# Scan phase of a language-model tower: decays in two PSUM buffers, GpSimd's products at steps 3 to 11, silu of z at step 17, 128 plus 64 output rows

## The chip, the cores and the metric

The kernel runs on one core of a Trainium2 chip. The metric is the device time of one execution in microseconds; the median of three runs of the kernel before is 3302.11 us (3300.88 to 3305.76).

## What is computed

The input is 32 sequences of 256 token ids; the model width is 192. A tower of five parts runs on them: a token embedding with a trace memory, an attention whose weights depend on positions only, a feed-forward net with mixed weights, the part called here phase C, and a mixture of eight experts with two chosen per token. The change lies in phase C, which is, per sequence of L tokens:

```python
xn = _layernorm(x, norm1_w, norm1_b)
x_gcn = xn @ gcn_w + gcn_b + conv1d(xn, conv_w, 7 taps) + conv_b      # 192 -> 192, "graph"
xm, z = split(xn @ m_in_w)                                            # 384 + 384 channels
xm = silu(causal_conv(xm, 4 taps))
dt, Bm, Cm = split(xm @ m_xproj_w)                                    # 12 + 16 + 16
dt = softplus(dt @ m_dt_w + m_dt_b)
# scan over tokens, 384 channels x 16 states
h[t] = exp(dt[t] * A) * h[t-1] + dt[t] * Bm[t] * xm[t]
y = sum_over_states(h * Cm) + m_D * xm
x_mamba = (y * silu(z)) @ m_out_w                                     # 384 -> 192, "mamba"
gate = sigmoid(x_gcn @ gate_gcn_w + gate_gcn_b + x_mamba @ gate_mamba_w + gate_mamba_b)
fused = gate * x_gcn + (1.0 - gate) * x_mamba
out = _layernorm(fused @ out_w + out_b + residual, norm2_w, norm2_b)
```

All of it is in float32.

## The kernel before

Tokens are worked on in 16 blocks of 512 (`BT`), which are two sequences of 256 (`SPB` = 2). Phase C is a software pipeline over the blocks. Each engine has a body for block i (`body_pe`, `body_act`, `body_dve`, `body_gp`, `body_sp`) that goes through 24 steps k (`STEPS`); at given steps it also does a piece of the front of block i+1 (norm, transposes, input convolution, projections, softplus) or of the back of block i-1 (mamba, gate, output, second norm). The engines are tied together by semaphores only (`Event`); each engine's queue runs strictly in the order in which the body writes it.

One step is one group of 128 (channel, state) rows for both halves of a tile, 1024 columns of 256 tokens. Its chain is:

- GpSimd (`dbx_step`, L825) builds the scan's input, u times B, in one of six SBUF buffers `hb`, three steps ahead; it needs the state sum of six steps earlier, which frees the buffer.
- ScalarE (`decay`, L1538) writes exp(dt * A) into a decay buffer, two steps ahead; four activations of 255 columns. The first column of each sequence must be zero and is reset (L1516) where a scan wrote over it.
- VectorE (`scan_dve`, L1998) runs the scan, in place in the decay buffer, or, for a step in `ON_POOL`, from the decay buffer into `hb`.
- The product with C is VectorE's (`product_dve`, L2006), or GpSimd's for the steps in `ON_POOL` (`hc_gp_step`, L830), which then reads and writes SBUF only.
- TensorE (`state_sum`, L1321) adds the four states of a row group: four products of 128 x 32 weights over 256 columns, each into its own 32 PSUM partitions.

Decay buffers: `decay_home(k)` gives PSUM banks 0 and 1 or 2 and 3 in turn, and for the steps in `SPARE` (13 and 16) an SBUF buffer `spare`, part of `front_rows`. A decay waits for the last reader of its buffer: the scan where the step's product is GpSimd's, else VectorE's product. Only because `spare` overlaps the rows of u does `u_gp` wait for scan 16.

PSUM banks 5, 6 and 7 serve everything else. The z projection (`z_proj`, L1231 and L1233) uses 5, 6 and 6; `z_act` (L1602) copies it out, waiting for the gating of the block before (`yz_gp`, L839), and `z_silu_act` (L1613) takes the silu at step 11, in one table group with the silu of xm (L1608) and the tanh of the gate (L1657). The graph (`gcn`, L1263), mamba (`mamba_out`, L1284) and gate (`gate_pe`, L1297) products each make their 192 output rows as two times 96 rows of 512 columns in bank 7. A graph half is 11 accumulated products; three of its 22 (`GCN_TAIL`) run in steps 0 and 1 of the next block. Copies out of bank 7 are `gcn_act` (L1637), `mo_act` (L1644), `gate_act` (L1652). GpSimd then does the fusion in three operations on 96 x 1024 (L846, L851, L853), `out_pe` (L1307) the output product, with the bias as a 97th row of ones, and `out_dve` (L1949) adds the residual. `x_proj`, `low_act` (L1619), `dt_proj` (L1247), `softplus_act` (L1626 to L1631), `dt_dve` (L1933) and `u_gp` (L863, L867) make dt and u of the next block; SyncE's queue stores them and loads them back, spread (L563).

```python
                ahead = k + DA_AHEAD
                if ahead < STEPS:
                    if ahead not in SPARE:
                        decay(act, i, ahead)
                    if ahead + 1 in SPARE:
                        decay(act, i, ahead + 1)
                elif front:
                    decay(act, i + 1, ahead - STEPS)
```

## Time and profile before

| quantity | value |
|---|---|
| median of 3 runs | 3302.11 us (3300.88 to 3305.76) |
| the profiled execution | 3307.8 us |
| its span | 3305.8 us |
| scan phase (first scan to end of the last) | 768.6 to 2367.4 us |
| TensorE busy | 2786.7 us (84%) |
| GpSimd busy | 1962.9 us (59%) |
| VectorE busy | 1842.2 us (56%) |
| ScalarE busy | 1559.2 us (47%) |
| granted TensorE clock, mean | 0.889 |

The shares are over the whole span; only those of the scan phase bear on the change. "PE" is TensorE, "PEld" its weight loads, "DVE" VectorE, "ACT" ScalarE, "POOL" GpSimd, "SP" SyncE. A float32 product on TensorE is two instructions in these rows. The granted clock is 1.00 at 2.4 GHz and 0.50 at 1.2 GHz. In the timeline the columns are start and duration in us, then engine, line, operation, output and inputs with shapes, how many were merged, and in brackets the idle time of the engine before it with what ended it.

### The profile page before, as it was taken

How to read it: one execution, taken by the hardware profiler on the slowest of the kernel's cores; microseconds unless marked ns; L12 is line 12 of the kernel's file. 1: busy time of each engine (PE TensorE's matmuls, PEld its weight loads, DVE VectorE, ACT ScalarE, POOL GpSimd, SP SyncE). 2: the span in 40 equal slices, each digit the busy share in tenths (PEclk: the TensorE clock that was granted, in tenths of full speed). 3: DMA queues.
4: the chain of work that ended last, by engine and by line, in shares of the span. 5: the costliest groups of instructions: out<-in, count | busy, mean ns of one | idle time of the engine just before them, and what ended most of it. 6: DMA issues, size and time to landing. Idle time of an engine off the chain costs nothing. (4 is left out here: it accounts for less than half of the span.)

```text
span 3305.8 us, 48900 instructions
## 1 busy us (share of the span) xinstructions
PE 2786.7 (84%) x13980; PEld 1708.9 (52%) x13981; DVE 1842.2 (56%) x2959; ACT 1559.2 (47%) x3453; POOL 1962.9 (59%) x1095
## 2 busy tenths in 40 slices
PE   3679999966888888888888888888656599999998
PEld 3557777732232332333323323322245499999998
DVE  2322222316888888888888888889667511111111
ACT  1212233226667667676676666766433233333332
POOL 5401111107899998899889988899548533333333
PEclk9859999987988989988989889898855599999999
DMA  4310000003333322333323323223033477777675
GB/s 119 105 26 15 9 14 14 10 15 123 109 110 109 109 86 86 104 102 109 101 75 106 109 96 109 92 82 118 17 120 100 127 162 163 162 162 163 163 163 115
DMA packets 169122, 320.32 MB, mean 97 GB/s; under 512 B 27716, under 2 KB 108189, under 8 KB 168774
## 3 DMA queue, kind: packets, MB, share of 16 engines
q1 hardware_dynamic: 140230, 286.95, 28.7%
q0 software_dynamic: 28800, 32.40, 5.3%
q8 instruction: 27, 0.44, 0.1%
q14 instruction: 65, 0.53, 0.0%
HBM read 247.28 MB, written 59.49 MB: 93 GB/s over the span
## 5 line engine op out<-in xcount | busy, mean ns | idle before, releaser
L825 POOL TENSOR_TENSOR arena<-arena 128x1024 f32<-128x1024 f32 x336 | 823.0, 2467 | 23.3 <-DMA arena<-u_scratch 18.7
L1998 DVE TENSOR_TENSOR_SCAN ps<-ps,arena 128x1024 f32<-128x1024 f32 x320 | 731.9, 2287 | 166.7 <-ACT ps L1538 150.4
L1538 ACT ACTIVATE ps<-arena,nega 128x255 f32<-128x255 f32 x1408 | 581.9, 459 | 10.1 <-DVE arena L1998 7.4
L755 POOL DMA_INDIRECT out_dram<-arena x136 | 212.0, 1559 | 466.6 <-DMA out_dram<-arena 232.2
L1321 PE MATMUL ps<-arena,fold 128*32 128x256 f32 x3072 | 267.0, 428 | 195.2 <-DVE arena L2006 102.8
L2006 DVE TENSOR_TENSOR arena<-ps,arena 128x1024 f32<-128x1024 f32 x320 | 391.3, 1223 | 10.1
L1263 PE MATMUL ps<-arena,wconv 128*96 128x512 f32 (+1 forms) x704 | 390.2, 685 | 1.7 <-ACT arena L1627 1.7
L1007 PE MATMUL ps<-arena 96*128 96x128 f32 x3264 | 389.8, 276 | 0.0
L1007 PEld LDWEIGHTS ps<-arena 96*128 96x128 f32 x3264 | 385.6, 193 | 0.0
L1473 ACT ACTIVATE arena<-ps 128x768 f32<-128x768 f32 x136 | 110.3, 811 | 455.0 <-PE ps L1007 455.0
L1321 PEld LDWEIGHTS ps<-arena,fold 128*32 128x32 f32 x3072 | 64.9, 113 | 484.0 <-DVE arena L2006 240.5
L1023 PE MATMUL ps<-arena 128*128 x1632 | 287.4, 326 | 0.0
L1217 PE MATMUL ps<-arena,wcx 128*128 128x512 f32 x576 | 272.4, 610 | 6.7 <-ACT arena L1594 3.4
L1023 PEld LDWEIGHTS ps<-arena 128*128 128x128 f32 x1632 | 261.8, 190 | 0.0
L776 POOL TENSOR_TENSOR arena<-arena,exps_half 128x4 f32<-128x4 f32 x32 | 32.4, 1012 | 384.7 <-DVE arena L1881 384.7
L2044 DVE TENSOR_SCALAR arena<-ps,arena 128x192 f32<-128x192 f32 x136 | 56.8, 418 | 337.9 <-PE ps L1023 337.8
L1263 PEld LDWEIGHTS ps<-arena,wconv 128*96 128x96 f32 (+1 forms) x704 | 116.8, 185 | 224.5 <-issue 224.4
L1516 ACT ACTIVATE ps<-arena 128x4 f32<-128x4 f32 x320 | 53.7, 168 | 302.6 <-DVE arena L2006 301.9
L1217 PEld LDWEIGHTS ps<-arena,wcx 128*128 128x128 f32 x576 | 105.1, 191 | 145.7 <-issue 128.0
L1159 PE MATMUL ps<-arena 96*128 96x512 f32 x384 | 170.0, 592 | 1.1 <-ACT arena L1491 1.1
L1897 DVE TENSOR_TENSOR arena<-arena,ps 128x768 f32<-128x768 f32 x16 | 15.3, 954 | 277.5 <-PE ps L1137 277.5
L830 POOL TENSOR_TENSOR arena<-arena 128x1024 f32<-128x1024 f32 x64 | 150.1, 2345 | 32.6 <-DVE arena L1998 32.6
(267 smaller groups left out, 4347.9 us busy)
## 6 DMA issues: line engine op xcount, KB each, us to landing
arena<-w_dram SPq DMA_DIRECT2D x136, 576.0 KB, 4.6
arena<-dt_scratch SPq DMA_DIRECT2D x96, 512.0 KB, 3.8
arena<-u_scratch SPq DMA_DIRECT2D x96, 512.0 KB, 5.1
arena<-bc_scratch SPq DMA_DIRECT2D x120, 256.0 KB, 3.7
arena<-slots_scratch SPq DMA_DIRECT2D x136, 97.0 KB, 3.3
dt_scratch<-arena SPq DMA_DIRECT2D x96, 128.0 KB
u_scratch<-arena SPq DMA_DIRECT2D x96, 128.0 KB
out_dram<-H SPq DMA_DIRECT2D x16, 384.0 KB, 2.6
```

Of the source, the lines that this page charges most:

```text
L755: gp.indirect_dma_start(out=out, out_offset=bass.IndirectOffsetOnAxis(ap=tok_s[j], axis=0), in_=ys[j], in_offset=None, compute_op=ALU.add) ...
L825: nc.gpsimd.tensor_tensor(quarters(hb[k % HRING]), quarters(ub[q % 2]), state_row(Bb[j][m], k), ALU.mult)\
L830: nc.gpsimd.tensor_tensor(quarters(hb[k % HRING]), quarters(hb[k % HRING]), state_row(Cb[j][k % GROUPS], k), ALU.mult)\
L1007: last = nc.tensor.matmul(ps[:, 2 * j + f // 3, (f % 3) * P:(f % 3 + 1) * P], w, xT[j][:, k, :], start=(k == 0), stop=(k == KT - 1))
L1023: ins = nc.tensor.matmul(ps[:, 5 + h, 0:D], hTs[h][:, f, :], w, start=(f == 0), stop=(f == FT - 1))
L1159: last = nc.tensor.matmul(ps[:, 6 + f % 2, :], w0[:, k, f * P:(f + 1) * P], x2T[:, k, :], start=(k == 0), stop=(k == KT - 1))
L1217: last = nc.tensor.matmul(ps[:, 5 + f, :], wcx[:, r, f * P:(f + 1) * P], xnT[j][0:P, k, :, tap:tap + SEQ], start=(r == 0), stop=(r == CTAP ...
L1263: last = nc.tensor.matmul(ps[0:KP, 7, :], wconv[0:rows, r, m * KP:(m + 1) * KP], xnT[j][0:rows, k, :, tap:tap + SEQ], start=(r == 0), stop ...
L1321: last = nc.tensor.matmul(ps[32 * s:32 * s + 32, 4, t0:t0 + SEQ], fold[:, :], quarter(hb[k % HRING], s), start=(m == 0), stop=(m == GROUPS ...
L1538: last = nc.scalar.activation(quarter(buf, s)[:, 1:SEQ], quarter(dtb[q % 2], s)[:, 1:SEQ], ACT.Exp, scale=nega[:, c:c + 1])
L1998: V.tensor_tensor_scan(out=buf if k in ON_POOL else da, data0=da, data1=buf, initial=0.0, op0=ALU.mult, op1=ALU.add).then_inc(scan.sem, 1)
L2006: V.tensor_tensor(quarters(hb[k % HRING]), quarters(decay_buf(k)), state_row(Cb[j][k % GROUPS], k), ALU.mult).then_inc(hc.sem, 1)
```

## The change

- `ON_POOL` is (3, 5, 8, 11) instead of (5, 8, 13, 16). `SPARE` is gone: `decay_home(k)` is `2 * (k % 2)`, so all decays lie in PSUM. ScalarE still makes decay k+2 at step k. `u_gp` no longer waits for a scan.
- The z projection uses banks 5, 6, 7. Its third product now waits for both graph copies of the block before and for the softplus reads of bank 7. `z_act` for it moves from step 0 to 1, the second graph copy from step 1 to 0. `mamba_out` waits for that z copy.
- All 22 graph products are in steps 16 to 23 (`GCN_AT`); none are left for the next block. The state sum of step 23 comes behind the graph products of that step, not before them.
- The silu of z moves from step 11 to 17, followed by a load of the exp and log table; the copy of the low rows (`low_act`) moves from the end of step 11 to step 12, behind decay 14.
- Graph, mamba and gate make 128 rows of 512 columns (m = 0), then 64 rows (m = 1) as two products of 256 columns, one per sequence, the first into PSUM partitions 0 to 63 and the second into 64 to 127. `xg`, `xmb` and `gate` become 128 x 768. The gate's second input part has 64 rows per sequence at partitions 0 or 64; between its two halves TensorE waits for its own earlier products (`gt_rows`). The output product is three products per 128 tokens (bias row, 128 rows, 64 rows) instead of two.
- The weights of gate and output are loaded in that layout: 11 more DMAs in the first group, one more in the second.

The core of the diff:

```diff
-ON_POOL = (5, 8, 13, 16)
-SPARE = (13, 16)
-GCN_AT = {16: 4, 17: 1, 18: 4, 19: 2, 21: 2, 22: 3, 23: 3}
-GCN_TAIL = 19
+ON_POOL = (3, 5, 8, 11)
+GCN_AT = {16: 4, 17: 2, 18: 3, 19: 2, 20: 1, 21: 2, 22: 4, 23: 4}
 def decay_home(k):
-    return 4 if k in SPARE else 2 * (sum(n not in SPARE for n in range(k)) % 2)
+    return 2 * (k % 2)
...
-        spare = front_rows[:, 4:6, :]
...
-        xg = carve(KP, KT, BT)
-        xmb = carve(KP + 1, KT, BT)
+        xg = carve(P, BT + SEQ)
+        xmb = carve(P, BT + SEQ)
...
         def u_gp(gp, i, j, f):
             if f < 2:
                 gp.wait_ge(dt_kept.sem, dt_kept.at(i, f + 1))
                 gp.wait_ge(stored[f].sem, stored[f].at(i - 1))
-                gp.wait_ge(scan.sem, scan.at(i - 1, SPARE[-1] + 1))
...
         def z_proj(pe, i, j, f):
...
             elif f == 2:
-                pe.wait_ge(z_kept.sem, z_kept.at(i, 2))
-            bank = (5, 6, 6)[f]
+                pe.wait_ge(gcn_kept.sem, gcn_kept.at(i - 1))
+                pe.wait_ge(sp_relu.sem, sp_relu.at(i))
+                pe.wait_ge(sp_abs.sem, sp_abs.at(i))
+            bank = 5 + f
...
         def gcn(pe, i, j, a, b, front=True):
...
-                last = nc.tensor.matmul(ps[0:KP, 7, :], wconv[0:rows, r, m * KP:(m + 1) * KP],
-                                        xnT[j][0:rows, k, :, tap:tap + SEQ], start=(r == 0), stop=(r == CPROD - 1))
+                flags = dict(start=(r == 0), stop=(r == CPROD - 1))
+                if m == 0:
+                    last = nc.tensor.matmul(ps[:, 7, :], wconv[0:rows, r, 0:P], xnT[j][0:rows, k, :, tap:tap + SEQ],
+                                            **flags)
+                else:
+                    for h in range(SPB):
+                        last = nc.tensor.matmul(ps[LOW * h:LOW * (h + 1), 7, 0:SEQ], wconv[0:rows, r, P:D],
+                                                xnT[j][0:rows, k, h, tap:tap + SEQ], **flags)
...
         def mamba_out(pe, i, j, m, more=True):
             if m == 0:
+                if more:
+                    pe.wait_ge(z_kept.sem, z_kept.at(i + 1))
...
         def gate_pe(pe, i, m):
...
+            ops = ((wgg, xg), (wgm, xmb))
+            if m == 0:
+                for h, (w, x) in enumerate(ops):
+                    if h == 1:
+                        last.then_inc(gt_rows.sem, 1)
+                        pe.wait_ge(gt_rows.sem, gt_rows.at(i))
+                    nc.tensor.matmul(ps[:, 7, :], w[:, 0, 0:P], x[:, part(0)], start=(h == 0), stop=False)
+                    for n, (w, x) in enumerate(ops):
+                        last = nc.tensor.matmul(ps[:, 7, cols(h)], w[half(h), 1, 0:P], x[half(h), part(1)],
+                                                start=False, stop=(h == 1 and n == 1))
+            else:
+                for n, (w, x) in enumerate(ops):
+                    for h in range(SPB):
+                        nc.tensor.matmul(ps[half(h), 7, 0:SEQ], w[:, 0, P:D], x[:, cols(h)], start=(n == 0), stop=False)
+                    for h in range(SPB):
+                        last = nc.tensor.matmul(ps[half(h), 7, 0:SEQ], w[half(h), 1, P:D], x[half(h), part(1)],
+                                                start=False, stop=(n == 1))
...
         def body_pe(pe, i, j, front=True, back=True, front2=True):
             for k in range(STEPS):
-                last_of_tile = k % (2 * GROUPS) == 2 * GROUPS - 1
+                last_of_tile = k in (7, 15)
...
-                    if k == 0:
-                        gcn(pe, i - 1, 1 - j, GCN_TAIL, GCN_TAIL + 1)
-                    if k == 1:
-                        gcn(pe, i - 1, 1 - j, GCN_TAIL + 1, 2 * CPROD)
...
         def body_act(act, i, j, front=True, back=True, front2=True):
             for k in range(STEPS):
-                ahead = k + DA_AHEAD
-                if ahead < STEPS:
-                    if ahead not in SPARE:
-                        decay(act, i, ahead)
-                    if ahead + 1 in SPARE:
-                        decay(act, i, ahead + 1)
-                elif front:
-                    decay(act, i + 1, ahead - STEPS)
-                if k == 0:
+                for n in range(STEPS):
+                    if decay_before(n) == k:
+                        if n > k:
+                            decay(act, i, n)
+                        elif front:
+                            decay(act, i + 1, n)
+                if back and k == 0:
+                    gcn_act(act, i - 1, 1)
+                if k == 1:
                     z_act(act, i, 2)
                 if front and k == 0:
                     xn_act(act, i + 1, 1 - j, range(TPB))
-                if back and k == 1:
-                    gcn_act(act, i - 1, 1)
...
                 if k == 11:
                     if front:
                         xm_silu_act(act, i + 1, 1 - j)
-                    z_silu_act(act, i)
                     if back:
                         tanh_act(act, i - 1)
                     exp_ln_table(act)
-                    if front:
-                        low_act(act, i + 1)
+                if front and k == 12:
+                    low_act(act, i + 1)
+                if k == 17:
+                    z_silu_act(act, i)
+                    exp_ln_table(act)
```

## Rows read from the trace of the kernel before

**Rows 1.** Windows of block 4: length, busy of PE, PEld, DVE, ACT, POOL, clock, DMA.

```profile
1155.70:1257.50 101.80, 88.84 (x348) 32.09 (x348) 86.35 (x70) 69.31 (x168) 92.50 (x43) 0.90 0.30 99
```

**Rows 2.** Timeline of VectorE: starts of blocks 1, 4 and 15, and block 4.

```profile
854.00 2.29 DVE L1998 TENSOR_TENSOR_SCAN ps<-ps,arena 128x1024 f32<-128x1024 f32 x1
...
1155.66 2.30 DVE L1998 TENSOR_TENSOR_SCAN ps<-ps,arena 128x1024 f32<-128x1024 f32 x1
...
1170.90 2.30 DVE L1998 TENSOR_TENSOR_SCAN ps<-ps,arena 128x1024 f32<-128x1024 f32 x1 [4.25 <-ACT ps L1538]
...
1174.37 2.29 DVE L1998 TENSOR_TENSOR_SCAN ps<-ps,arena 128x1024 f32<-128x1024 f32 x1
...
1194.74 2.30 DVE L1998 TENSOR_TENSOR_SCAN ps<-ps,arena 128x1024 f32<-128x1024 f32 x1 [1.41 <-ACT ps L1538]
...
1212.78 2.30 DVE L1998 TENSOR_TENSOR_SCAN ps<-ps,arena 128x1024 f32<-128x1024 f32 x1 [4.29 <-ACT ps L1538]
...
1219.71 2.54 DVE L1998 TENSOR_TENSOR_SCAN arena<-arena 128x1024 f32<-128x1024 f32 x1
...
1224.03 1.29 DVE L1933 SCALAR_TENSOR_TENSOR arena<-ps,arena 128x512 f32<-128x512 f32 x2 [1.14 <-ACT arena L1631]
...
1225.75 2.30 DVE L1998 TENSOR_TENSOR_SCAN ps<-ps,arena 128x1024 f32<-128x1024 f32 x1 [0.43 <-ACT ps L1538]
...
2270.24 2.30 DVE L1998 TENSOR_TENSOR_SCAN ps<-ps,arena 128x1024 f32<-128x1024 f32 x1
```

**Rows 3.** Waits of the scan phase: us in total, times, longest.

```profile
DVE ps L1998 <- ACT ps L1538: 150.4, 57, 4.3
...
DVE arena L1949 <- PE ps L1307: 30.6, 12, 6.9
```

**Rows 4.** Groups of the scan phase by shape: busy us, mean ns | idle before.

```profile
L1998 DVE TENSOR_TENSOR_SCAN ps<-ps,arena 128x1024 f32<-128x1024 f32 x320 | 731.9, 2287 | 166.7 <-ACT ps L1538 150.4 <-POOL arena L825 16.0
...
L1998 DVE TENSOR_TENSOR_SCAN arena<-arena 128x1024 f32<-128x1024 f32 x32 | 112.3, 3508 | 0.0
```

**Rows 5.** Timeline of ScalarE in block 4.

```profile
1165.47 0.60 ACT L1602 ACTIVATE arena<-ps 128x512 f32<-128x512 f32 x1 [3.95 <-POOL arena L839]
...
1203.23 1.28 ACT L1608 ACT_TABLE_LOAD   x1
...
1204.52 1.27 ACT L1608 ACTIVATE arena<-ps,vc 128x512 f32<-128x512 f32 x2
...
1206.70 1.47 ACT L1613 ACTIVATE arena<-arena 128x1536 f32<-128x1536 f32 x1
...
1238.36 0.18 ACT L1516 ACTIVATE ps<-arena 128x4 f32<-128x4 f32 x1 [7.25 <-DVE arena L2006]
```

**Rows 6.** Timeline of GpSimd around the start of block 4.

```profile
1153.99 1.81 POOL L808 TENSOR_TENSOR arena<-arena,wo 128x768 f32<-128x768 f32 x1 [1.60 <-ACT arena L1672]
...
1167.70 6.99 POOL L825 TENSOR_TENSOR arena<-arena 128x1024 f32<-128x1024 f32 x3
```

**Rows 7.** Timeline of TensorE in block 4.

```profile
1175.11 0.64 PE L1321 MATMUL ps<-arena,fold 128*32 128x256 f32 x8
...
1190.48 1.88 PE L1297 MATMUL ps<-arena,wgm 96*96 96x512 f32 x4
...
1213.00 0.64 PE L1321 MATMUL ps<-arena,fold 128*32 128x256 f32 x8 [2.80 <-POOL arena L830]
...
1213.57 5.43 PE L1247 MATMUL ps<-PT,wz_wdt 13*128 13x512 f32 x6
```

**Rows 8.** Windows of the dt products of block 4, columns as in rows 1.

```profile
1213.50:1219.00 5.50, 5.50 (x14) 1.85 (x14) 5.43 (x4) 3.53 (x10) 5.42 (x3) 0.51 0.35 110
```

**Rows 9.** Timeline of TensorE behind the last scan.

```profile
2369.24 5.56 PE L1263 MATMUL ps<-arena,wconv 128*96 128x512 f32 x12
```

**Rows 10.** Timeline of SyncE's queue: last of the weight loads, next transfer.

```profile
176.60 1.29 SPq L654 DMA_DIRECT2D nega<-A_log_dram  x2
...
206.75 0.75 SPq L547 DMA_DIRECT2D arena<-arena  x1
```

More of the change, by code:

```diff
@@ L96, in decay_before @@
     return n
-assert (STEPS - len(SPARE)) % 2 == 0 and set(SPARE) <= set(ON_POOL)
 def nth(steps, name):
@@ L649, in _ @@
             sp.dma_start(fold[:, :], d["pick"][0:32, :].unsqueeze(1).broadcast_to([32, 4, 32])).then_inc(s_wc, 16)
-            sp.dma_start(vc[0:KP, 4:12], d["vc_fm"]).then_inc(s_wc, 16)
+            for rows, c, src in ((slice(0, KP), 4, d["vc_fm"][:, 0::2]), (slice(KP, P), 4, d["vc_fm"][0:P - KP, 1::2]),
+                                 (slice(0, LOW), 5, d["vc_fm"][P - KP:KP, 1::2]),
+                                 (slice(LOW, P), 5, d["vc_fm"][P - KP:KP, 1::2])):
+                sp.dma_start(vc[rows, c:12:2], src, allow_slow_non_contiguous=True).then_inc(s_wc, 16)
             sp.dma_start(vc[:, 12:33], d["vc_ch"]).then_inc(s_wc, 16)
@@ L664, in _ @@
             sp.sem_inc(s_alone, 1)
[L665 removed]
+            sp.wait_ge(s_wc, 16 * 55)
             sp.sem_inc(s_alone, 1)
@@ L852, in fuse_gp @@
             gp.wait_ge(fuse.sem, fuse.at(i, 1))
-            nc.gpsimd.tensor_tensor(xmb[0:KP], gate, xmb[0:KP], ALU.add).then_inc(fuse.sem, 1)
+            nc.gpsimd.tensor_tensor(xmb, gate, xmb, ALU.add).then_inc(fuse.sem, 1)
         def u_gp(gp, i, j, f):
@@ L1283, in mamba_out @@
             for k in range(DT3):
[L1284 to L1285 removed]
+                flags = dict(start=(k == 0), stop=(k == DT3 - 1))
+                if m == 0:
+                    last = nc.tensor.matmul(ps[:, 7, :], wmo[:, k, 0:P], xm[j][:, k, :], **flags)
+                else:
+                    for h in range(SPB):
+                        last = nc.tensor.matmul(ps[LOW * h:LOW * (h + 1), 7, 0:SEQ], wmo[:, k, P:D],
+                                                xm[j][:, k, h * SEQ:(h + 1) * SEQ], **flags)
             last.then_inc(mo_ready.sem, 1)
@@ L1294, in gate_pe @@
                 pe.wait_ge(gt_kept.sem, gt_kept.at(i, m))
-            ops = [(w, x[0:KP], k) for w, x in ((wgg, xg), (wgm, xmb)) for k in range(KT)]
-            for n, (w, x, k) in enumerate(ops):
-                last = nc.tensor.matmul(ps[0:KP, 7, :], w[:, k, m * KP:(m + 1) * KP], x[:, k, :],
-                                        start=(n == 0), stop=(n == 3))
+            half = lambda h: slice(LOW * h, LOW * (h + 1))
+            cols = lambda h: slice(h * SEQ, (h + 1) * SEQ)
+            ops = ((wgg, xg), (wgm, xmb))
+            if m == 0:
+                for h, (w, x) in enumerate(ops):
[6 more added lines that the diff above has]
+                                                start=False, stop=(h == 1 and n == 1))
+            else:
+                for n, (w, x) in enumerate(ops):
+                    for h in range(SPB):
+                        nc.tensor.matmul(ps[half(h), 7, 0:SEQ], w[:, 0, P:D], x[:, cols(h)], start=(n == 0), stop=False)
+                    for h in range(SPB):
+                        last = nc.tensor.matmul(ps[half(h), 7, 0:SEQ], w[half(h), 1, P:D], x[half(h), part(1)],
+                                                start=False, stop=(n == 1))
             last.then_inc(gt_ready.sem, 1)
@@ L1305, in out_pe @@
             for t in range(TPB):
-                for k in range(KT):
-                    last = nc.tensor.matmul(tile_in(5, t), xmb[0:KP + k, k, t * P:(t + 1) * P], wout[0:KP + k, k, :],
-                                            start=(k == 0), stop=(k == KT - 1))
+                h, at = t // 2, BT + t % 2 * P
+                rows = slice(LOW * h, LOW * (h + 1))
+                nc.tensor.matmul(tile_in(5, t), ones[:, :], b1row[:, :], start=True, stop=False)
+                nc.tensor.matmul(tile_in(5, t), xmb[:, t * P:(t + 1) * P], wout[:, 0, :], start=False, stop=False)
+                last = nc.tensor.matmul(tile_in(5, t), xmb[rows, at:at + P], wout[rows, 1, :], start=False, stop=True)
             last.then_inc(out_ready.sem, 1)
@@ L1511, in decay_buf @@
             b = decay_home(k)
-            return spare if k in SPARE else ps[:, b:b + 2, :]
+            return ps[:, b:b + 2, :]
         def reset(act, k):
@@ L1527, in decay @@
                 product_done(act, ib, before)
-            if k == SPARE[0]:
-                for f in range(2):
-                    act.wait_ge(stored[f].sem, stored[f].at(i))
-            if k == SPARE[0] or before not in ON_POOL:
+            if before not in ON_POOL:
                 reset(act, k)
@@ L1660, in half_act @@
             act.wait_ge(gt_tanh.sem, gt_tanh.at(i))
-            nc.scalar.activation(gate, gate, ACT.Identity, scale=0.5, bias=half[0:KP, :]).then_inc(gt_half.sem, 1)
+            nc.scalar.activation(gate, gate, ACT.Identity, scale=0.5, bias=half).then_inc(gt_half.sem, 1)
         def rs_x_act(act, i, j):
@@ L1967, in fuse_dve @@
             dve.wait_ge(fuse.sem, fuse.at(i, 1))
-            V.tensor_tensor(xmb[0:KP], gate, xmb[0:KP], ALU.add).then_inc(fuse.sem, 1)
+            V.tensor_tensor(xmb, gate, xmb, ALU.add).then_inc(fuse.sem, 1)
         def tail_dve(dve, i):
```

58 lines of the change are left out of this document (31 added, 27 removed).

## The prediction

> **What bounds the kernel now.** I read the page's busy slices first: the change lies in the scan phase, from the first scan at 768 us to 2367 us, 16 blocks; ahead of it and behind it only weight loads change. Then the windows view of one block (number 4, 101.8 us, a typical one): VectorE is busy 86.4, GpSimd 92.5, TensorE 88.8 and ScalarE 69.3 us [rows 1]. No engine is full, so the block is a ring of waits. Blocks 1 to 14 take (2270.24 - 854.00) / 14 = 101.2 us each [rows 2]. Third, the waits view names what VectorE waits for: decays of ScalarE, 150.4 us in all, and the output product, 30.6 [rows 3]; its timeline shows where: 4.25 us before scan 3, 1.41 before scan 10, 4.29 before scan 14 [rows 2]. Below, t is time after the block's first scan (1155.66), and S3 the start of scan 3.
>
> **The spare buffers.** Decays 13 and 16 lie in SBUF. Their 32 scans take 3508 ns in the mean, against 2287 for a scan out of PSUM [rows 4]: 39 us, 2.4 per block, and GpSimd's products stretch beside them. With all decays in PSUM this goes, on both engines, and VectorE's floor is 84 us per block. The Trainium skill ("SBUF — State Buffer", on the shared port pair) says that a VectorE operation with two SBUF inputs and a GpSimd operation that reads SBUF shut each other out for a whole instruction; by that rule, the trace agrees, with 3508 against 2287 ns. Not all 39 us lie on the path: scan 14 waits for a decay anyway.
>
> **Steps 0 to 3.** Now the copy of z (L1602) waits for GpSimd's gating until t 9.8; behind it stand decay 3 (1.75 with its reset) and the eight copies of the next block's norm (the 3.1 us that are left up to S3) [rows 5], so S3 is at 15.2. After: decay 2 ends at 5.9 as now, then half a graph copy (0.45, estimated from the 0.41 us start to start of a decay's 255 columns), the eight copies to 9.45, decay 3 to 11.2. S3 is 11.3, against 10.9 by VectorE alone: gain 3.9. The z copy comes behind decay 3, and GpSimd's gating is done by then. The price lies on TensorE: its third z product now waits for the graph copy (t 6.3), and state sum 0 is queued behind it, which alone GpSimd's build 6 wants, at t 14.5: free; without that slack it would be some 3 us.
>
> **S3 to S10, where most of this is lost.** Product 3 goes to GpSimd, whose order is fixed: tail, builds 2 to 6, product 3. The first tail operation starts at t -1.7, behind ScalarE's norm, and the builds run as now, 2.33 us each: the run of three from 1167.70 is builds 5 to 7, so build 6 ends at t 16.7 [rows 6] and product 3 at 19.1. TensorE waits for it with all that follows: sum 3, four convolution products, sum 4, mamba product 1, a convolution, sum 5, four more, sums 6 and 7, gate product 0. Now sum 3 is at t 19.45 and that gate product ends at 36.7 [rows 7]: 17.3 us. After: a 512-column product is two instructions of 0.43, so nine convolutions are 7.7, five sums 2.9, the gate product 3.6 with its own new wait, the packed mamba product 1.3 instead of 2.6: 15.6. The end is at 19.1 + 15.6 = 34.7 at full clock, 2.0 earlier. But TensorE will have idled up to 3.7 us, and after idling it runs at half clock for some us: behind a wait of 2.80 us the six dt instructions take 5.43 us instead of 2.6, at a granted clock of 0.51, the 1.2 GHz level [rows 7, 8]. 3.4 us at half clock cost 1.7. Gate copy and decay 10 follow, 2.5 us: S10 is 37.2 to 38.9, against 39.1 now [rows 2]. I take the middle: gain 1.0. The product that VectorE no longer makes in step 3 is lost in this too; it will show as new gaps in steps 8 to 10.
>
> **The packed halves** (64 rows of two sequences side by side in two column groups). No row shows groups of 64. The nearest is the state sum: eight instructions of 256 columns in four groups of 32 take 0.64 us, one by one they would take 8 x 0.213 = 1.7 [rows 7]. So I cost a pair at 0.43, not 0.86: for 11 graph, 3 mamba and 4 gate products 7.7 us of TensorE per block, the output's four added products +1.3. The bounds are nothing gained and this; I take this, as the nearest row has it. The graph products lie in steps 16 to 23, beside VectorE; only the mamba and gate ones (3.0) are on the path. ScalarE's copies and GpSimd's three fusion operations shrink from 1024 columns to 768, 1.6 us per block of GpSimd, beside other work.
>
> **S10 to S14.** Gate product 1 ends 5.1 us behind gate product 0; its copy and decay 12 are no later than VectorE. Step 11 has no product on VectorE, so S13 = S10 + 9.1. ScalarE, after decay 13 (S10 + 7.4): table load 1.28, three silus 1.9, tanh 0.85, table load 1.28, decay 14 1.75 and latencies: S14 = S10 + 14.65. Now it is 1212.78 - 1194.74 = 18.0 [rows 2], with the silu of z (1.5), the SBUF decay (1.7) and a row copy (0.6) in between, which have left. Gain 3.4; the bound below is 2.9, if gate product 1 is not packed.
>
> **S14 to S19.** Decay 16, softplus 5.0 and decay 17 end at S14 + 12.0; VectorE, with two whole steps of 3.47, scan 16, skip, product 16 and two dt operations of 1.3 together, is there at S14 + 12.35. Now it is 12.97 here, with an SBUF scan of 2.54 [rows 2]; with the mean scan of 3.5 up to 13.9. Gain 1.4. The output product starts at S17 and takes 3.9 us at full clock, against 5.75 until VectorE asks: the mean wait of 30.6 / 15 = 2.0 [rows 3] falls to 0.7, half clock at times. Gain 1.3.
>
> **Silu of z at step 17** costs ScalarE 1.28 + 1.47 + 1.28 = 4.05 us [rows 5], two table loads more than now. It stands before decay 20, where ScalarE idles 7.25 us [rows 5], some 5 after the gains above: hidden; uncovered it costs 4.05. The Trainium skill ("ScalarE: Activation LUTs", What ACT_TABLE_LOAD costs) gives about 2.66 us for a switch, load and drain; by it the insert would be 6.8 us and stick out by 1 or 2. In the trace the silu starts 0.01 us behind the load's end.
>
> **Ends.** Block 0 gains about 1.5, block 15 about 4.5. After the last scan the graph remainder of 5.56 us [rows 9] shrinks to waits, 4 us gained; packed products 2.8, VectorE's fusion and the copies 1.5, less 1.3 for the output: 7. Eleven more weight DMAs at 0.65 us on SyncE's queue end at 185, and its next transfer waits until 206.75 [rows 10]: nothing. One more DMA before the phase: 1.
>
> **The sum.** 1.0 + 3.4 + 1.4 + 1.3 = 7.1 per block, so 14 blocks give 99; ends 13 - 1 = 12; together 111, rounded to 110. The profiled execution took 3307.8 (span 3305.8): 3197.8. The median of the runs is 5.7 lower: 3192.
>
> **Rivals.** (A) TensorE doesn't give this: pairs run one behind the other (mamba +1.3, gate +1.7), or half clock covers 7 to 10 us of S3 to S10. S10 is at 41, S14 - S10 gives 2.9, the rest 2.1: 3 per block, 42 + 10, so 3250. For it: the idling ahead of product 3. Against: state sums do overlap. The Trainium skill ("TensorEngine Tiling (Array Packing)", Key Properties) says that changing the tiling mode drains TensorE. The trace has that change at every state sum, with some 0.2 us of tail; the packed gate products add several, and this would lead to A. (B) Full clock in S3 to S10 and no wait for the output: 1.9 + 3.4 + 1.4 + 2.0 = 8.7 per block, 3168. (C) What one stretch gains the next gives back, because GpSimd (92.5 busy less 3.3 of stretching and 1.6) or the landings of u come last: within 0.2%. Against it: that is 88 us, under the 94 of my block. (D) Slower: the wait for product 3 drops the clock, and it stays at the half level until gate product 0 ends. 15.6 us become 31.2, S10 is at 52.8, 13.7 later than now, against 6.1 gained behind it: 14 x 7.6 - 12 = 94 us more, 3396. It decides from 17 us at half clock in that stretch; the one shown lasts 5.5 [rows 8].
>
> **Chances.** Forecast 0.51, A 0.22, B 0.14, C 0.04, D 0.09. The range is 3150 to 3275, the cases A and B with a margin for the unmeasured pair; C and D stay outside. A measurement tells 0.2% from no change: faster 0.87, same 0.04, slower 0.09.
>
> **What the profile will show.** All scans near 2.29 us, GpSimd's products at 2.35; the gap before scan 3 under 1; a wait of TensorE for product 3; gaps of VectorE in steps 8 to 10 and 2 us before scan 14; none before scan 20; a pair of 64-row products in 0.43. The forecast is wrong if S10 isn't within 37 to 39.5, if S14 - S10 isn't near 14.7, or if decay 20 comes late.

## The result and the profile after

The changed kernel takes **3271.5 us** (median of 4 runs, 3269.1 to 3273.9) against 3301.8 (3300.9 to 3305.8): ratio 0.9906, 95% interval 0.9889 to 0.9923. It is faster, by 30 us where 110 were forecast; the time lies within the range that was given. The profiled executions differ by 38.7 us (3307.8 and 3269.1; the span of after is 3267.1), and what follows is read from these.

The windows view of block 4 of after, and of three stretches of it (columns: busy of PE, PEld, DVE, ACT, POOL, then granted clock, DMA share, GB/s):

```profile
1149.90:1247.90 98.00, 86.01 (x396) 32.72 (x396) 84.99 (x69) 70.65 (x170) 86.72 (x43) 0.86 0.31 103
...
1152.00:1165.60 13.60, 9.39 (x37) 3.87 (x38) 13.21 (x9) 11.13 (x30) 13.40 (x8) 0.50 0.21 72
1216.40:1220.20 3.80, 3.80 (x19) 2.22 (x16) 3.77 (x3) 1.69 (x6) 3.80 (x3) 1.00 0.83 253
1220.30:1227.10 6.80, 6.80 (x13) 3.23 (x13) 2.43 (x8) 4.12 (x4) 6.72 (x5) 0.50 0.38 128
```

The block takes 98.0 us in place of 101.8 [rows 1]. Blocks 1 to 14 take 98.6 in the mean against 101.2; they alternate between 98.0 and 100.0.

The groups view of the scans in after:

```profile
L2028 DVE TENSOR_TENSOR_SCAN ps<-ps,arena 128x1024 f32<-128x1024 f32 x320 | 731.5, 2286 | 86.1 <-ACT ps L1565 68.8 <-POOL arena L828 16.6
L2028 DVE TENSOR_TENSOR_SCAN arena<-ps,arena 128x1024 f32<-128x1024 f32 x64 | 146.3, 2286 | 31.0 <-ACT ps L1565 30.8
```

The slow form of [rows 4] is gone; all 384 scans take 2286 ns. VectorE's waits in the scan phase of after:

```profile
DVE ps L2028 <- ACT ps L1565: 68.8, 35, 2.7
DVE arena L1979 <- PE ps L1343: 64.7, 15, 5.1
DVE arena L2028 <- ACT ps L1565: 30.8, 33, 2.1
```

Against [rows 3] the wait for decays fell from 150.4 to 99.6 us, and the one for the output product doubled, from 30.6 to 64.7. The timeline of VectorE in block 4 of after shows both; it answers to [rows 2]:

```profile
1149.91 2.30 DVE L2028 TENSOR_TENSOR_SCAN ps<-ps,arena 128x1024 f32<-128x1024 f32 x1
...
1161.22 2.29 DVE L2028 TENSOR_TENSOR_SCAN arena<-ps,arena 128x1024 f32<-128x1024 f32 x1 [0.33 <-ACT ps L1565]
...
1188.24 2.30 DVE L2028 TENSOR_TENSOR_SCAN ps<-ps,arena 128x1024 f32<-128x1024 f32 x1 [2.45 <-ACT ps L1565]
...
1202.92 2.30 DVE L2028 TENSOR_TENSOR_SCAN ps<-ps,arena 128x1024 f32<-128x1024 f32 x1 [2.02 <-ACT ps L1565]
...
1215.03 2.28 DVE L2028 TENSOR_TENSOR_SCAN ps<-ps,arena 128x1024 f32<-128x1024 f32 x1
1218.49 2.29 DVE L2028 TENSOR_TENSOR_SCAN ps<-ps,arena 128x1024 f32<-128x1024 f32 x1
1224.97 1.39 DVE L1979 SCALAR_TENSOR_TENSOR arena<-H,arena,ps 128x192 f32<-128x192 f32 x4 [4.19 <-PE ps L1343]
...
1229.00 2.27 DVE L2028 TENSOR_TENSOR_SCAN ps<-ps,arena 128x1024 f32<-128x1024 f32 x1
```

With t from the block's first scan: S3 11.3, S10 38.3, S14 53.0, S17 65.1, all as forecast. Then step 18 takes 10.5 us where 6.6 were forecast (the mean of 7.9 in before less 1.3). The timeline of TensorE shows why:

```profile
1216.39 0.59 PE L1341 MATMUL ps<-b1row,ones 1*128 1x192 f32 x2
1216.91 0.59 PE L1342 MATMUL ps<-wout,arena 128*128 128x192 f32 x2
1217.43 0.59 PE L1343 MATMUL ps<-wout,arena 64*128 64x192 f32 x2
...
1222.66 1.01 PE L1342 MATMUL ps<-wout,arena 128*128 128x192 f32 x2
1223.60 1.01 PE L1343 MATMUL ps<-wout,arena 64*128 64x192 f32 x2
1224.54 2.08 PE L1269 MATMUL ps<-arena,wconv 128*128 128x512 f32 x2
```

Each product (two instructions) begins 0.52 us behind the one before at full clock and 0.94 us at half, where 2 x 0.16 and twice that were expected. From product to product the number of contraction rows changes: 1, 128, 64, 1. The whole output product lasts 1224.54 - 1216.39 = 8.2 us. That gave theory M: each change of the number of contraction rows (the row mode, as the expectations call it) costs time.

### The profile page after: what moved, and what is told of

Read it like the earlier page. It is cut to its first block and busy times, and to the rows that moved or that the text cites. A ratio compares the mean times of both kernels' runs of the same rounds, so it can differ in the third digit from the quotient of the medians.

```text
span 3267.1 us, 50444 instructions
## 1 busy us (share of the span) xinstructions
PE 2782.4 (85%) x14748; PEld 1743.9 (53%) x14749; DVE 1806.8 (55%) x2958; ACT 1582.3 (48%) x3469; POOL 1887.8 (58%) x1095
## 5 line engine op out<-in xcount | busy, mean ns | idle before, releaser
L828 POOL TENSOR_TENSOR arena<-arena 128x1024 f32<-128x1024 f32 x336 | 786.8, 2358 | 29.3 <-DMA arena<-u_scratch 11.8
L2028 DVE TENSOR_TENSOR_SCAN ps<-ps,arena 128x1024 f32<-128x1024 f32 x320 | 731.5, 2286 | 86.1 <-ACT ps L1565 68.8
L1565 ACT ACTIVATE ps<-arena,nega 128x255 f32<-128x255 f32 x1536 | 635.0, 459 | 11.1 <-DVE arena L2028 7.7
L2036 DVE TENSOR_TENSOR arena<-ps,arena 128x1024 f32<-128x1024 f32 x320 | 391.1, 1222 | 9.5
L1219 PE MATMUL ps<-arena,wcx 128*128 128x512 f32 x576 | 286.4, 636 | 3.4 <-ACT arena L1621 3.4
L2065 DVE COPY arena<-arena 128x1 f32<-128x1 f32 x136 | 20.9, 154 | 467.7 <-DMA out_dram<-arena 454.0
L1269 PE MATMUL ps<-arena,wconv 128*128 128x512 f32 (+1 forms) x352 | 228.4, 790 | 0.0
L2028 DVE TENSOR_TENSOR_SCAN arena<-ps,arena 128x1024 f32<-128x1024 f32 x64 | 146.3, 2286 | 31.0 <-ACT ps L1565 30.8
L833 POOL TENSOR_TENSOR arena<-arena 128x1024 f32<-128x1024 f32 x64 | 150.7, 2354 | 0.6 <-DVE arena L2028 0.6
```

Of the source, the lines that this page charges most:

```text
L828: nc.gpsimd.tensor_tensor(quarters(hb[k % HRING]), quarters(ub[q % 2]), state_row(Bb[j][m], k), ALU.mult)\
L833: nc.gpsimd.tensor_tensor(quarters(hb[k % HRING]), quarters(hb[k % HRING]), state_row(Cb[j][k % GROUPS], k), ALU.mult)\
L1219: last = nc.tensor.matmul(ps[:, 5 + f, :], wcx[:, r, f * P:(f + 1) * P], xnT[j][0:P, k, :, tap:tap + SEQ], start=(r == 0), stop=(r == CTAP ...
L1269: last = nc.tensor.matmul(ps[:, 7, :], wconv[0:rows, r, 0:P], xnT[j][0:rows, k, :, tap:tap + SEQ], **flags)
L1565: last = nc.scalar.activation(quarter(buf, s)[:, 1:SEQ], quarter(dtb[q % 2], s)[:, 1:SEQ], ACT.Exp, scale=nega[:, c:c + 1])
L2028: V.tensor_tensor_scan(out=buf if k in ON_POOL else da, data0=da, data1=buf, initial=0.0, op0=ALU.mult, op1=ALU.add).then_inc(scan.sem, 1)
```

## The experiments

The experiments ran beside 7 runs of before each time, whose medians were 3302.7 to 3306.3 us; the ratios of the experiments are to these. The last column is the mean of blocks 2 to 14.

| kernel | median us | ratio to before (95%) | period of blocks 1 to 14 | step 18, mean |
|---|---|---|---|---|
| before | 3301.8 | 1 | 101.2 | 7.9 |
| after | 3271.5 | 0.991 (0.989 to 0.992) | 98.6 | 10.6 |
| scan side alone, 96 plus 96 rows | 3260.8 | 0.986 (0.984 to 0.987) | 98.1 | 6.2 |
| layout alone, 128 plus 64 rows | 3363.4 | 1.017 (1.015 to 1.020) | 104.9 | 13.1 |
| after, output product grouped | 3221.2 | 0.975 (0.973 to 0.976) | 95.5 | 6.9 |
| after, output product padded | 3221.6 | 0.975 (0.973 to 0.977) | 95.3 | 7.2 |
| the same, bias with one row | 3245.7 | 0.983 (0.981 to 0.984) | 96.9 | 8.8 |
| output and gate padded | 3215.1 | 0.972 (0.971 to 0.974) | 95.1 | 6.9 |

**The scan side alone.**

The order of after (the steps of GpSimd's products, two decay buffers, z copy, silu and graph products at their steps) is kept; put back is the layout, here its core:

```diff
-        xg = carve(P, BT + SEQ)
+        xg = carve(KP, KT, BT)
-        wout = sb("wout", [P, KT, D])
+        wout = sb("wout", [KP + 1, KT, D])
```

> The kernel after with the graph, mamba and gate products put back to 96 plus 96 output rows (and the output product back to its 8 products over 96 and 97 contraction rows); what remains of the change is the order of the scans, decays and activations. Theory M (each change of the row mode of TensorE within the output and the gate product costs about 0.2 us at full clock, 0.3 at half): step 18 falls from 10.6 to about 6.7 us (the output product from 8.2 to 4 us); the 96-row halves make the graph, mamba and gate products longer by about 1.5 us a block in all, of which the late y of step 8 takes up to 1.5; time 3225 to 3250 us. Rival H (the output product is late because the clock is halved after TensorE's idle time, and the layout has no part in it): step 18 stays above 9 us and the time at 3270 or more.

It took 3260.8 us, 10.7 less than after, so the layout as a whole costs time even in the changed order. Step 18 fell to 6.2 us: the output product, 16 instructions over 96 and 97 rows, takes 2.7 us in every block, and VectorE no longer waits for it. The cost of having no packed halves shows elsewhere, in the timeline of VectorE in block 4:

```profile
1186.15 2.29 DVE L1987 TENSOR_TENSOR_SCAN arena<-ps,arena 128x1024 f32<-128x1024 f32 x1 [4.10 <-ACT ps L1527]
```

Scan 8 waits 4.1 us here, 3.5 in the mean, where after waits 0.9 in the mean. I had priced the missing pairs at 1.5 us a block; S10 came at 41.5 against 39.1 and S14 - S10 at 16.2 against 14.7, 3.9 us in all. This is why the run missed its 3225 to 3250. Not all of it is shown to be the pairs: 1.6 of the 3.9 us are there at S3 already (12.9 against 11.3), ahead of the block's mamba and gate products; what makes S3 late was not tried.

**The output product grouped by kind.**

```diff
-            for t in range(TPB):
+            for n in range(3):
+                for t in range(TPB):
...
-                nc.tensor.matmul(tile_in(5, t), ones[:, :], b1row[:, :], start=True, stop=False)
-                nc.tensor.matmul(tile_in(5, t), xmb[:, t * P:(t + 1) * P], wout[:, 0, :], start=False, stop=False)
-                last = nc.tensor.matmul(tile_in(5, t), xmb[rows, at:at + P], wout[rows, 1, :], start=False, stop=True)
+                    last = nc.tensor.matmul(tile_in(5, t), x, w, start=(n == 0), stop=(n == 2), skip_group_check=True)
```

> The kernel after with the 12 products of the output product in another order: four with one contraction row, then four with 128, then four with 64. The same products, the same instructions, 3 changes of row mode in place of 12. Theory M: 9 changes fewer, 0.2 to 0.3 us each, take 1.8 to 2.5 us from the output product of each block (8.2 to about 6 us) and 2.7 us from the one behind the last scan; 14 blocks and the end give 28 to 38 us: 3234 to 3244 us. Rival N (each product costs 0.5 us whatever stands next to it, because of its size or its number): 3271 us, output product 8.2 us. Rival H (clock): 3271 us as well.

This kernel doesn't give the full output. The likely reason is that the start of a bank's second tile takes the bias of its first tile away, so that two tiles of four lack it; this was not looked at apart. The instructions are the same 24. The timeline of TensorE in block 4 (a merged row keeps the name of its first instruction):

```profile
1208.86 1.56 PE L1344 MATMUL ps<-b1row,ones 1*128 1x192 f32 x8
1210.35 2.43 PE L1344 MATMUL ps<-wout,arena 128*128 128x192 f32 x16
1212.70 0.70 PE L1269 MATMUL ps<-arena,wconv 128*128 128x512 f32 x1
```

The same 24 instructions take 3.8 us, not 8.2, and the kernel 50 us less. N and H both said 3271: both fall. I had expected 28 to 38 us; the 64-row products of the two sequences, now neighbours, also run side by side (of the 16 instructions of the second row the eight with 128 rows take 1.50 us, the eight with 64 rows 0.85), and the output product stays at full clock in every block.

**The output product padded to 128 rows.**

`ones` is now 128 x 128 with 1/128 in each place, `b1row` holds the bias on every partition, and `wout[:, 1, :]` and `high[:, 2, :]` the 64 low rows of the first and the second sequence with zeros in the other half:

```diff
+        high = carve(P, 3, D)
...
-        b1row = sb("b1row", [1, D])
-        ones = sb("ones", [1, P])
+        b1row = sb("b1row", [P, D])
+        ones = sb("ones", [P, P])
...
-                last = nc.tensor.matmul(tile_in(5, t), xmb[rows, at:at + P], wout[rows, 1, :], start=False, stop=True)
+                last = nc.tensor.matmul(tile_in(5, t), xmb[:, at:at + P], (wout[:, 1, :], high[:, 2, :])[h],
+                                        start=False, stop=True)
```

> The kernel after with an output product whose 12 products all have 128 contraction rows (weights of each sequence padded with zero rows, the bias as 128 equal rows of ones times 1/128 of it); the gate product stays as it is. Theory M: no change of mode is left in the output product, 24 instructions of 0.16 us: about 4 us at full clock and up to 5 with a part at half clock, in place of 8.2; step 18 from 10.6 to about 7; times 14 is 50 us, and behind the last scan 11.2 falls to 7.7 at half clock (24 of 0.32): 3213 to 3222 us. Rival N (number of products): nothing is gained, 3271 us. Rival H (half clock alone): at most 0.5 us a block, 3264 us or more.

TensorE in block 4:

```profile
1212.67 0.59 PE L1343 MATMUL ps<-b1row,ones 128*128 128x192 f32 x2
1213.10 0.49 PE L1344 MATMUL ps<-wout,arena 128*128 128x192 f32 x2
1213.42 0.49 PE L1345 MATMUL ps<-wout,arena 128*128 128x192 f32 x2
...
1216.35 0.49 PE L1345 MATMUL ps<-arena 128*128 128x192 f32 x2
1216.67 1.88 PE L1271 MATMUL ps<-arena,wconv 128*128 128x512 f32 x4
```

Products follow at 0.32 us, and the whole takes 4.0 us. The time is 3221.6 us, 49.9 under after, where 49 to 58 were expected: M holds in size.

**One row for the bias again.**

```diff
-                nc.tensor.matmul(tile_in(5, t), ones[:, :], b1row[:, :], start=True, stop=False)
+                nc.tensor.matmul(tile_in(5, t), ones[0:1, :], b1row[0:1, :], start=True, stop=False)
```

> The kernel with the padded output product, but its four bias products with one contraction row again, in place of 128: 12 products, 8 changes of row mode (0 in the padded one, 12 in after). Theory M with 0.19 us a change at full clock (0.09 before the first instruction of the new kind, 0.10 before its second): the output product takes 4.0 + 8 x 0.19 = 5.5 us, up to 6 at half clock; step 18 from 7.2 to 8.7 us; the time 14 x 1.5 + 3 = 21 to 26 us over the padded kernel, 3240 to 3250 us. If only the 64-row products are dear: as the padded kernel, 3221 us.

`ones` holds 1 again. 3245.7 us, 24.1 more than padded, with 21 to 26 expected. The timeline:

```profile
1219.17 0.59 PE L1343 MATMUL ps<-b1row,ones 1*128 1x192 f32 x2
1219.69 0.59 PE L1344 MATMUL ps<-wout,arena 128*128 128x192 f32 x2
1220.12 0.49 PE L1345 MATMUL ps<-wout,arena 128*128 128x192 f32 x2
1220.54 0.59 PE L1343 MATMUL ps<-b1row,ones 1*128 1x192 f32 x2
```

A round of three products is 1.37 us against 0.975: 0.20 us for each of its two changes. With 0, 8 and 12 changes the output product takes 4.0, 5.4 and 8.2 us. Of the last, 12 x 0.2 = 2.4 are changes at full clock; the other 1.8 come from the half clock that block 4 of after has from 1220.3 on. What brings the clock down there stays open. It stayed up in every block with no change and with eight. But it also falls in before, whose output product has 96 and 97 rows only; in block 4 it takes 4.3 us, where 2.7 is its time at full clock. The timeline of before:

```profile
1229.65 4.48 PE L1307 MATMUL ps<-wout,arena 96*128 96x192 f32 x16
```

**The gate product padded too,** on top of the padded output product. The edit, against after, also takes away the wait between the two halves:

```diff
-                    if h == 1:
-                        last.then_inc(gt_rows.sem, 1)
-                        pe.wait_ge(gt_rows.sem, gt_rows.at(i))
...
-                        last = nc.tensor.matmul(ps[:, 7, cols(h)], w[half(h), 1, 0:P], x[half(h), part(1)],
+                        last = nc.tensor.matmul(ps[:, 7, cols(h)], low_w(w, h)[:, 0:P], x[:, part(1)],
```

> As the run before, and the gate products with 128 contraction rows throughout, without the wait between their two halves. Theory M: gate rows 0 falls from 4.4 to 3.7 us and rows 1 from 2.3 to 1.8 us; the y sum of step 8, for which VectorE waits 1.85 us, comes up to 0.7 us earlier each block: 3203 to 3215 us, 5 to 12 us under the run with the padded output product. Rival G (the gate product is covered by other waits): the same time as that run within 3 us.

3215.1, 6.4 less. Gate rows 0 take 3.55 us in block 4 in place of 4.35, rows 1 1.9 in place of 2.3, as M had it. What that is worth is not settled: the intervals of the two kernels overlap (0.971 to 0.974 and 0.973 to 0.977), and their profiled executions differ by 1.6 us only (3216.8 and 3218.4), which rival G allows. In these two traces scan 10 waits 1.7 us for its decay in place of 2.5, but scans 3 and 8 wait longer (1.1 and 1.9 us in the mean, where the padded output product alone leaves 0.75 and 0.66), and S10 is at 39.7 against 39.1.

**The graph copy first.**

```diff
             for k in range(STEPS):
+                if back and k == 0:
+                    gcn_act(act, i - 1, 1)
                 for n in range(STEPS):
...
-                if back and k == 0:
-                    gcn_act(act, i - 1, 1)
```

> The kernel after with one thing moved: at step 0 ScalarE copies the second graph sum out before the decays of step 2, not behind them and the decays of step 1. TensorE's projection of z (part 2) waits 5.6 us for that copy in each block, and the granted clock is halved for some 13 us behind the wait. Theory C (the halved clock costs a third of the missing gain): the projection starts at about 1.5 us in place of 6.3, the clock stays at its upper level in steps 2 to 5, the y sum of step 8 comes about 1 to 2 us earlier: 3240 to 3258 us. Theory M (the output product is what counts, and here it is as late as before): the wait moves ahead but the scans are led by decays and the late steps stay: 3263 to 3273 us.

3272.5 us (0.989, 0.988 to 0.991), 1.0 more than after, as theory M had it. The waits of TensorE in the scan phase and its window in block 4 say why:

```profile
PE ps L1356 <- POOL arena L833: 52.9, 20, 5.5
PE ps L1235 <- ACT arena L1664: 36.6, 15, 3.2
...
1152.00:1165.60 13.60, 10.69 (x38) 4.16 (x39) 13.21 (x9) 11.96 (x33) 13.40 (x8) 0.54 0.12 45
```

The wait for the copy fell from 85.4 to 36.6 us, but the one for GpSimd's product rose from 36.5 to 52.9, and the granted clock stayed at 0.54 (0.50 in after). So the copy by itself is worth nothing. What the half clock in steps 2 to 5 costs, which was theory C's point, this run doesn't test, since it did not bring the clock up; that rival stays open. Put on top of the padded kernel:

> Both: all products of gate and output with 128 contraction rows, and the graph copy first. If the two costs are separate, the gains add: the time of the padded kernel (3215.1) less what the moved copy alone gave. If TensorE's chain no longer limits steps 5 to 8 once the gate is padded: 3212 to 3217 us.

it took 3216.0 us, 0.8 more than without: nothing there either.

**The last y ahead of the residual addition,** on top of that:

```diff
                     tail_gp(gp, i - 1, 1)
-                    tail_gp(gp, i - 1, 2)
+                    if front:
+                        tail_gp(gp, i - 1, 2)
...
             yz_gp(gp, NB - 1, 1, 1)
+            tail_gp(gp, NB - 2, 2)
```

> The kernel of the run before with the last block's multiplication of y by silu of z put ahead of GpSimd's residual addition of 1.8 us behind the last scan: in the padded kernel TensorE waits 4.0 us there for it. Expected: the mamba product starts 1.8 us earlier; TensorE's idle time in front of it falls from 4.0 to 2.2 us; 1.5 to 2.5 us under the run before, and up to 4 if the clock then stays up.

3212.4 us, 3.6 less, though the intervals of the two overlap (0.971 to 0.974 and 0.970 to 0.973). TensorE behind the last scan (at 2276.5):

```profile
2280.63 5.49 PE L1301 MATMUL ps<-arena,wmo 128*128 128x512 f32 x6 [2.21 <-POOL arena L843]
```

The wait fell from 4.02 to 2.21 as expected; the mamba product runs at half clock after it all the same (5.49 us, against 2.8 at full clock in block 3 of after).

**The layout alone,** in the order of before: the hunks of the first run the other way round.

> The kernel before with the other half of the change alone: 128 plus 64 rows for graph, mamba, gate and output product; three decay buffers, silu of z at step 11 and the steps of GpSimd's products as before. Theory M: the output product takes 8.2 us in place of 4.0 and step 18 gains 4 us, steps 3 to 10 lose 2 to 3 us by the packed pairs; 0.5 to 2 us a block more than before, and 6 us more behind the last scan: 3310 to 3335 us. If the layout costs nothing by itself but only in the changed order: 3270 to 3290 us.

3363.4 us, 58.5 more than before: the sign as M had it, the size well above. Its block 4:

```profile
1239.51 0.59 PE L1344 MATMUL ps<-b1row,ones 1*128 1x192 f32 x2
...
1241.07 1.00 PE L1344 MATMUL ps<-b1row,ones 1*128 1x192 f32 x2
1242.00 1.01 PE L1345 MATMUL ps<-wout,arena 128*128 128x192 f32 x2
...
1249.92 1.39 DVE L1990 SCALAR_TENSOR_TENSOR arena<-H,arena,ps 128x192 f32<-128x192 f32 x4 [6.88 <-PE ps L1346]
```

Nearly the whole output product falls to half clock, 10 us, and it starts late, so step 18 is 13.1 us. In the means of blocks 2 to 14, step 18 takes 5.2 us more than in before, S10 is 0.5 later, S10 to S14 1.5 shorter and S14 to S17 0.4: 3.8 a block. My 0.5 to 2 had left out the half clock. The halves don't add: -43.6 and +58.5 would be +15, and both together gave -30.

**Less than that at step 18.** Two runs ask what is late next:

```diff
-                nc.tensor.matmul(tile_in(5, t), ones[:, :], b1row[:, :], start=True, stop=False)
-                nc.tensor.matmul(tile_in(5, t), xmb[:, t * P:(t + 1) * P], wout[:, 0, :], start=False, stop=False)
+                nc.tensor.matmul(tile_in(5, t), xmb[:, t * P:(t + 1) * P], wout[:, 0, :], start=True, stop=False)
```

> The kernel with the padded output product, without its four bias products (the output lacks the bias of the attention's projection: work is left out). 16 instructions of 0.16 us in place of 24: the output product takes 2.7 us in place of 4.0. If TensorE's output product still decides step 18: 1.3 us a block, 14 x 1.3 + 2.6 behind the last scan: 3199 to 3203 us. If VectorE is no longer kept by it for all of that (its wait in the padded kernel is about 0.4 us in some blocks): 3 to 12 us, 3209 to 3218 us.

3224.9 us (0.976, 0.974 to 0.978), no gain: neither case had that. The 3.4 more than with the bias lie within the noise. Step 18 did fall, from 7.2 to 6.3 us, and the wait for the output product went. But scans 3 and 8 now wait 1.5 and 2.5 us in the mean, where the padded kernel waits 0.75 and 0.66. At the end of block 4, GpSimd and then VectorE (scan 3 of block 5):

```profile
1232.80 2.36 POOL L830 TENSOR_TENSOR arena<-arena 128x1024 f32<-128x1024 f32 x1 [6.10 <-DMA arena<-u_scratch]
...
1245.13 1.81 POOL L817 TENSOR_TENSOR H<-H,arena 128x768 f32 x1 [0.22 <-POOL arena L813]
...
1252.02 2.29 DVE L2030 TENSOR_TENSOR_SCAN arena<-ps,arena 128x1024 f32<-128x1024 f32 x1 [2.95 <-ACT ps L1567]
```

GpSimd waits 6.1 us for a transfer of u, and its residual addition reaches 1246.9; ScalarE's eight norm copies wait for it, and decay 3 behind them. This is theory Q. To test it, the norm step ahead of that addition was cut to 8 of 192 columns, which leaves work out:

```diff
-                nc.gpsimd.tensor_tensor(o, o, (n2w, n2b)[n].unsqueeze(1).broadcast_to([P, TPB, D]),
+                c = (D, 8)[n]
+                nc.gpsimd.tensor_tensor(o[:, :, 0:c], o[:, :, 0:c],
+                                        (n2w, n2b)[n][:, 0:c].unsqueeze(1).broadcast_to([P, TPB, c]),
```

> The kernel without the bias products, in which GpSimd's second norm step of each block (1.8 us at steps 23 and 0, ahead of the residual addition and of ScalarE's normalisation behind it) works on 8 of 192 columns: work is left out. Theory Q (GpSimd, held up at step 21 by the transfer of u, up to 6 us, carries its lateness over the block's end, and so the decays of steps 3, 5 and 8 are late; that is what took back the gain of the run without bias): the gaps at steps 3 and 8 (1.5 and 2.5 us) fall by 1 to 1.8 us together: 3197 to 3211 us. Rival (ScalarE's or TensorE's own queue holds these decays): 3222 to 3226 us, as without it.

3196.8 us (0.968, 0.966 to 0.970), 28.1 less than the run before it. The same place:

```profile
1226.36 2.37 POOL L832 TENSOR_TENSOR arena<-arena 128x1024 f32<-128x1024 f32 x1 [4.53 <-DMA arena<-u_scratch]
...
1236.69 0.25 POOL L814 TENSOR_TENSOR arena<-arena,lnbrow 128x32 f32<-128x32 f32 x1
1237.15 1.80 POOL L819 TENSOR_TENSOR H<-H,arena 128x768 f32 x1 [0.22 <-POOL arena L814]
...
1244.33 2.29 DVE L2032 TENSOR_TENSOR_SCAN arena<-ps,arena 128x1024 f32<-128x1024 f32 x1
```

The gaps before scans 3 and 8 fell to 0.4 and 0.4, 3.1 us together where 1 to 1.8 were expected: 1.6 us of GpSimd gave 28 / 14 = 2.0 us a block. The rival (3222 to 3226) falls, and Q holds in this kernel: once the output product is fast, GpSimd's time at the end of a block counts. Why the gain is larger than the time taken away is not shown, nor is the transfer's part: here its wait is 4.5 us, not 6.1, and why it lands when it does was not tried.

**One graph product later,** in the padded kernel with both moves above, from step 16 to step 18:

```diff
-GCN_AT = {16: 4, 17: 2, 18: 3, 19: 2, 20: 1, 21: 2, 22: 4, 23: 4}
+GCN_AT = {16: 3, 17: 2, 18: 4, 19: 2, 20: 1, 21: 2, 22: 4, 23: 4}
```

> The padded kernel with the graph copy first and the last y ahead of the residual addition, and one graph product (two instructions, 0.6 us at half clock) moved from step 16, ahead of the output product, to step 18, behind it. VectorE's remaining wait for the output product (0.3 to 0.5 us in a block) is gone: 3204 to 3210 us. If the clock, and not the order, sets when the output product ends: 3212 us as before.

**3203.3 us** (0.9705, 0.9686 to 0.9725), the fastest that computes everything: 68 us under after, 99 under before. It is 9.1 under the kernel that it was put on, just past the 3204 to 3210 expected, though the intervals overlap (0.9701 to 0.9734 there). The output product starts at t 67.0 in place of 67.9, and the period is 94.3 us, next to the 94.1 that the forecast had. Step 18 gives only 0.2 us of that a block; S10 is 0.4 earlier too, which was not expected.

## Why the prediction was wrong in size

The forecast was 7.1 us a block; the mean of blocks 2 to 14 gives 2.5. Stretch by stretch:

| stretch | forecast gain | measured gain | in the padded kernel |
|---|---|---|---|
| up to S3 | 3.9 | 3.9 | 3.5 |
| up to S10, the former in it | 1.0 | 0.15 | 0.1 |
| S10 to S14 | 3.4 | 3.3 | 3.3 |
| S14 to S17 | 1.4 | 1.7 | 1.7 |
| step 18 | 1.3 | -2.7 | 0.7 |

**What held.** The scans out of PSUM and the z copy came as forecast, and so did the silu of z at step 17: its second table load and decay 20 in block 4 of after are

```profile
1223.18 1.28 ACT L1570 ACT_TABLE_LOAD   x1
1228.84 0.18 ACT L1546 ACTIVATE ps<-arena 128x4 f32<-128x4 f32 x1 [4.37 <-DVE arena L2036]
```

so of the 7.25 us of [rows 5] 4.4 are left: hidden, as forecast. TensorE waits for product 3, and the half clock behind that wait came in every second block: in block 3 the wait is 1.84 us, and the four convolution products behind state sum 3 take 5.4 us; in block 4 it is 0.83 us, and they take 3.7. The timeline of TensorE in both blocks:

```profile
1069.54 5.40 PE L1219 MATMUL ps<-arena,wcx 128*128 128x512 f32 x8
...
1169.53 3.71 PE L1219 MATMUL ps<-arena,wcx 128*128 128x512 f32 x8
```

That is the 1.7 us that the prediction had priced, and its middle was the mean of the two. S14 - S10 is 14.68 against 14.65. The packed pairs hold too: 12 mamba instructions of 64 output rows take 1.5 us.

**The step that failed** is "the output product starts at S17 and takes 3.9 us at full clock". Its time was that of an instruction with 96 or 97 contraction rows, 0.16 us, laid on a sequence that changes its rows twelve times; it took 7.0 to 8.2. The runs show the change of rows at 0.20 us and undo most of the loss by order alone (grouped) or by equal rows (padded). 4.0 of the 4.6 us missing per block are at step 18, 56 us in 14 blocks. The other half of the step was wrong too, by less: the product starts at t 67.9 in the mean, 2.0 us behind S17. The padded kernel starts it as late, so its 0.7 of the forecast 1.3 us is what is left with the length mended. The Trainium skill ("TensorEngine Tiling (Array Packing)", Key Properties) says that a change of the tiling mode drains TensorE. By that rule, the trace agrees, with 0.20 us at each change and none between products of equal rows; that it is a drain is the Trainium skill's word, and no run here can show it. The prediction saw 0.2 us of it at the state sums, weighed it for the gate alone and sent it to rival A; the place where it costs most is the output product. None of its signs of being wrong looked at that place, and by the means none of them fired (S10 39.1, S14 - S10 14.7, decay 20 in time).

**S10** was 0.85 us late in the mean. From state sum 3 to the end of gate rows 0 TensorE took 16.8 us in block 4 at full clock, where 15.6 stood in the sum: the gate 4.4 for 3.6, the nine convolutions 8.3 for 7.7. So S10 is 38.3 there, not 37.2, and 40.0 in the blocks with the half clock, where decay 8 is 2 us late. That padding the gate gives its 0.8 us back is not shown, as said above. Rival C, GpSimd's lateness coming last, had 4%; in the kernel without bias it is what counts (Q), after the output product was mended. In the padded kernels scans 3 and 8 wait as Q would have it, but Q was not tested there.

**The ends.** Block 0 lost 1.5 us where it was to gain 1.5, block 15 gained 6.4 (4.5). Behind the last scan 7 us were to go; 2.4 were added. TensorE there:

```profile
2332.25 4.88 PE L1298 MATMUL ps<-arena,wmo 128*128 128x512 f32 x6 [4.02 <-POOL arena L842]
...
2353.17 1.00 PE L1341 MATMUL ps<-b1row,ones 1*128 1x192 f32 x2 [5.75 <-DVE arena L1998]
...
2363.46 1.01 PE L1343 MATMUL ps<-wout,arena 64*128 64x192 f32 x2
```

The graph remainder of [rows 9] went, but TensorE then waits 4.0 us for GpSimd and runs the mamba product at the half level; and the output product takes 11.3 us there, against 4.7 in before. I had charged 1.3 more, not 6.6.

The sum: 14 x (98.6 - 94.1) = 63, block 0 3, the end 9.4, less 1.9 for block 15 and 1 for the DMA, whose cost isn't seen (the first scan is at 768.6 in both): 72.5, against 71.3 between the forecast gain and that of the profiles.

**Rivals.** The time lies between A (3250) and the range's upper end, but A's mechanism, pairs one behind the other or half clock in S3 to S10, isn't what happened (the granted clock is 0.92 there in block 4, and the packed mamba product takes 1.5 us). That 3271.5 lies inside the stated range is luck: the range was made from A and B, and neither is why. B's end to the output wait nearly came with the grouped order (step 18 6.9 us, against 6.2 where nothing waits), and D's lasting half clock in S3 to S10 did not come.

## What to carry to other kernels

Count the changes of row mode of TensorE in a sequence of small products, as one counts its instructions: with 192 columns a change costs more than the instruction. Sort the products by rows, or pad them with zero rows to the same number. A layout that saves columns can cost more than it saves at the one product that an engine waits for, and a change that pays by itself can be hidden by its partner: test the halves apart.
